# Decoder stack of twelve sublayers on eight cores: first loads split and reordered, context masks built in the second sublayer, a new order of turns

## The chip, the cores and the metric

One Trainium2 chip; the program runs on all eight cores, two of the sixteen sequences on each, with no traffic between cores. The metric is the device time in microseconds of the slowest core; lower is better. Engines are named as in the profile: PE (TensorE), DVE (VectorE), ACT (ScalarE), POOL (GpSimd), SP (SyncE, which here only issues DMAs).

## The reference, cut to what matters

The input x has 16 sequences of 256 tokens of 128 numbers, and each sequence has a context of 64 rows of 128 numbers with a mask of one byte for each row. Four layers of three sublayers are applied, each on the normalised x and added to it:

```
x = x + _L0_attn_ref(_layernorm(x), ...)              # L0a: causal in segments of 64 tokens, 16 heads of 8
x = x + _L0_xattn_ref(_layernorm(x), ctx_1024, ...)   # L0x: 256 tokens against the 64 context rows
x = x + _L0_ffn_ref(_layernorm(x), ...)               # L0f: 16 experts, each takes its own best tokens
x = x + _L1_attn_ref(...)                             # L1a
x = x + _L1_xattn_ref(..., ctx_1024, mask, ...)       # L1x: scores = where(mask, -inf, scores)
x = x + _L1_ffn_ref(...)                              # L1f: quantised
x = x + _L2_attn_ref(...)                             # L2a: 256 x 256, 16 heads
x = x + _L2_xattn_ref(...)                            # L2x
x = x + _L2_ffn_ref(...)                              # L2f: 8 experts of width 512, all computed
x = x + _L3_attn_ref(...)                             # L3a
x = x + _L3_xattn_ref(...)                            # L3x
x = x + _L3_ffn_ref(...)                              # L3f
```

Only L1x uses the mask.

## The kernel before

Each core holds its two sequences as two streams, 0 and 1, which run the same twelve sublayers with buffers of their own (names ending in `_0` and `_1`; `ps` is PSUM). All weights lie in one SBUF tile, `weights_sb`, in groups of columns (`GROUPS`, `LOAD_ORDER`); SP issues one DMA for a group, and an engine waits for a group's semaphore (`K.loaded`). The group `base` holds the identity, the causal masks and, at its end, the tables of the expert sublayer L0f (`slot`, `count`, `spread`): 804 columns, 402 KB. SP's list is written out by hand in `decoder` (L1902 to L1918): x of stream 0, `base`, the bias rows (1024 columns, 512 KB), the weights of L0a (257.5 KB), the selection matrices `heads` (512 KB), x of stream 1 (128 KB), then four small loads of context 0 (two of 32 KB, and the two masks), the weights of L0x, context 1, and the rest in the order of use.

What an engine does for a stream is a Python generator that yields between pieces (`program`, with one function for each sublayer and engine). The order of the work on an engine is then a string of digits (`ORDER`, L1653): a 0 or a 1 advances that stream's generator to its next yield, and a 2 the setup's (`setup_vector` on DVE, `setup_pool` on POOL). The hardware runs each engine's instructions strictly in the order so written, so a wait of one stream also holds what stands behind it from the other.

Three places matter below. First, the start. On DVE a stream's program opens with its norm (L142 to L159), waits for all four context loads and builds the two context masks (L1839, L1840), and only then goes on to L0a, whose `operands` step (L444, L453) makes the low halves of q and k that PE needs for L361. The values of L0a (L205, L207) need the first 256 columns of the bias rows as three bfloat16 parts, which `setup_vector` makes in `split` (L2031 to L2034) after four casts of `base` and one of `spread`:

```
    if kind == "vector":
        eng.wait_ge(context_loaded[n], 16 * 4)
        prepared(eng, "blank")
        nc.vector.tensor_scalar(S.mask_row[:], S.mask_row_u8[:], BIG, None, ALU.mult)
```

Second, the rest of `setup_vector`: one turn with the scaling of two weight groups (L2070 to L2078) and the split of the other 768 bias columns. Third, L2a: a unit of scores is made on PE (L681), DVE takes its maxima (L716), and ACT makes the exponentials (L700, 32 instructions a stream, each followed by a read of its sum). A stream's last exponential is followed by the product with V (L383), the output projection (L398 to L405), the next norm, and ACT's copy of the turned norm (L252), with which L2x begins. In the same way L254 begins the other sublayers, and L417, L425 and L432 copy projections into operands.

Of the kernel before, what the change touches and what calls it, by code (L numbers as in the profile page):

```python
# [24 lines left out]
BIG = -1e30  # L25
# [22 lines left out]
    "base": [("ident", 128), ("guard", 1), ("slot", 1), ("part", 2), ("mask_qk", 64), ("mask_kq", 64),  # L48
             ("count", 32), ("spread", 512)],
# [23 lines left out]
LOAD_ORDER = ["base", "L0a", "L0x", "L3x", "L3f", "L2a", "L0f", "L1a", "L1x", "L2x", "L3a", "L2f"]  # L73

def weight_columns():

    at, where, spans = 0, {}, {}
    for group in LOAD_ORDER:
        start = at  # L80
        for name, n in GROUPS[group]:
            where[group, name] = (at, n)
            at += n
        spans[group] = (start, at)
    return where, spans, at
# [91 lines left out]
def context_tensor(nc, pe, K, S, L, before):  # L177
# [3 lines left out]
    yield  # L181
    pe.wait_ge(V.sem, V.at(before, "x"))
# [659 lines left out]
def l0f_tensor(nc, pe, K, S, L, before):  # L842

    T, V, A, W = S.T, S.V, S.A, K.w
    K.loaded(pe, L)
    pe.wait_ge(A.sem, A.at(before, "xnT"))
# [738 lines left out]
def l3f_vector(nc, dve, link, K, S, L, before):  # L1585
# [38 lines left out]
    for e, r in enumerate(RANKS):  # L1624
# [29 lines left out]
        "0100000100100010001001000010101111000110011000000110101001000101001101000101011101010111011101101101"  # L1654
        "1101110101011010000100000111001100101111101110001100000010101000000000010001011011111010011110111001"
        "1001101110101001001010000011100100110001001001010111010110100110011101010011010101110001100100100010"
        "1111010101100011000000000111001001110010101010100001001110100011110111111011111111111111110101110001"
        "1000101000011001010000100111000010011001001100011100010100111011100101111101111001011011110100111010"
        "0000101011001101101001001000111000110111011101101110010101111000111"
    ),  # L1660
    vector=(
        "2002100010000000010011021211100111111001000202000000100000101110111011001112111011011000011001110111"
        "0001101100011100001010000110011000011000000010110111011100110011111100101001010001010100100001111011"
        "0000000000110110010101011111000110010011000111000110100111000000010101001111011111001010101101100110"
        "1011110010110011001100010111110101111011111101011001000010101000100110100000111011111011111111100000"
        "10001100110000010001101111011111111000001011010011011110101"
    ),
    scalar=(
        "0000010011110000100100000000100011111000001010111111000100000011111001110000111101111111100010110010"
        "0001011100011101011000000011010011000100000011111001101001000011110111101001001001000111010001010001"  # L1670
        "0001000111001011101011101101110011111011011100001100001111000110000000000100100011011011000000100001"
        "1101010001011111111111111111111111111110000010011111101000000000010000000000011000111111001110000011"
        "111011111111111110011011000100101011010111100001010000111100011111001101101101101"
    ),
    gpsimd=(
        "01000111000222222222221112220001110000001111110000000111111100011100011100011100011100110011"
# [7 lines left out]
def decoder(nc, x, ctx, ctx_t, mask_row, mask_col, weights, raw, sel2, upto, causal, heads, out):  # L1684

    where, spans, columns = weight_columns()
    with ExitStack() as stack:
# [3 lines left out]
        def sem(name):  # L1691
            return stack.enter_context(nc.semaphore(name))
# [61 lines left out]
        K.prepared, K.prepares, K.matrices_loaded = prepared, prepares, sem("matrices_loaded")  # L1754

# [9 lines left out]
        for n in range(STREAMS):  # L1765
            S = Stream()
            S.n = n
# [60 lines left out]
        def run(kind, eng, link=None):  # L1828

            def program(S):  # L1830
# [5 lines left out]
                if kind == "vector":  # L1836
                    eng.wait_ge(context_loaded[n], 16 * 4)
                    prepared(eng, "blank")
                    nc.vector.tensor_scalar(S.mask_row[:], S.mask_row_u8[:], BIG, None, ALU.mult)  # L1839
                    link(nc.vector.tensor_scalar(S.mask_col[:], S.mask_col_u8[:], BIG, None, ALU.mult))  # L1840
                before = "start"
                for L in LAYERS:
                    if n == 0 and L == "L0x":
                        if kind == "tensor":
                            yield from setup_tensor(nc, eng, K, S)
                        if kind == "scalar":
                            yield from setup_scalar(nc, eng, K)
# [39 lines left out]
        with nc.Block() as block:  # L1887
            @block.sync
            def _(sp):
# [4 lines left out]
                def load_x(n):  # L1894
                    sp.dma_start(streams[n].x, x[n]).then_inc(x_loaded[n], 16)
# [122 lines left out]
def setup_vector(nc, dve, K, streams, setup_chain, rows_loaded):  # L2018
# [44 lines left out]
    nc.vector.tensor_copy(K.ident_bf[:], K.ident)  # L2063
    K.prepares("vector", nc.vector.tensor_copy(K.spread_bf[:], K.w("base", "spread")), "ident")
# [3 lines left out]

    K.loaded(dve, "L3f")
# [10 lines left out]
    yield  # L2080
    split(1, FIRST_BIASES, BIASES - FIRST_BIASES)
# [164 lines left out]
```

## Time and profile before

| | us |
|---|---|
| three timed runs, median (lowest, highest) | 417.55 (417.52, 428.12) |
| the profiled execution, device time | 417.7 |
| span of its slowest core (5) | 415.1 |
| spans of all eight cores | 410.8 to 415.1 |
| PE, DVE, ACT busy on core 5 | 333.1, 226.5, 188.2 |

### The profile page before, as it was taken

How to read it: one execution, taken by the hardware profiler on the slowest of the kernel's cores; microseconds unless marked ns; L12 is line 12 of the kernel's file. 1: busy time of each engine (PE TensorE's matmuls, PEld its weight loads, DVE VectorE, ACT ScalarE, POOL GpSimd, SP SyncE). 2: the span in 40 equal slices, each digit the busy share in tenths (PEclk: the TensorE clock that was granted, in tenths of full speed). 3: DMA queues.
4: the chain of work that ended last, by engine and by line, in shares of the span. 5: the costliest groups of instructions: out<-in, count | busy, mean ns of one | idle time of the engine just before them, and what ended most of it. 6: DMA issues, size and time to landing. Idle time of an engine off the chain costs nothing.

```text
span 415.1 us, 6522 instructions; the slowest of 8 cores (410.8 to 415.1 us)
## 1 busy us (share of the span) xinstructions
PE 333.1 (80%) x2570; PEld 225.5 (54%) x2570; DVE 226.5 (55%) x642; ACT 188.2 (45%) x452; POOL 34.5 (8%) x54
## 2 busy tenths in 40 slices
PE   0798876989887779848778889999998498887865
PEld 0555443446374446415427679999996243554443
DVE  6563657456545484485796572432217980166453
ACT  1222233242443434489598368546453247543410
POOL 3004810000000010000100100000000000010020
PEclk9999995589997595956976999999999756897955
DMA  7999482000000000000000000000000000000000
GB/s 184 300 339 322 136 320 87 0 3 2 0 2 2 0 2 2 0 1 2 0 0 2 1 2 0 2 0 2 2 0 2 1 2 1 2 2 0 2 0 25
DMA packets 4077, 18.14 MB, mean 44 GB/s; under 512 B 1360, under 2 KB 2384, under 8 KB 3664
## 3 DMA queue, kind: packets, MB, share of 16 engines
q1 hardware_dynamic: 4048, 17.74, 13.5%
q8 instruction: 20, 0.33, 0.3%
q14 instruction: 9, 0.07, 0.1%
HBM read 17.47 MB, written 0.26 MB: 43 GB/s over the span
## 4 chain that ended last, share of the span: by engine, by line
PE 60%; DVE 21%; ACT 10%; issue 4%; DMA 1%; SPq 1%; POOL 1%; POOLq 0%; DVEq 0%; ACTq 0%
PE ps L1433 7%; PE ps L1446 7%; DVE negm L621 5%; PE ps L543 5%; PE ps L527 4%; ACT e L700 3%; PE ps L903 2%; PE ps L1264 2%; DVE negm L716 2%; PE ps L1255 2%; PE ps L1116 2%; PE ps L506 2%; DMA mask_col_u<-in_mask_col 1%; PE ps L555 1%; PE ps L493 1%
## 5 line engine op out<-in xcount | busy, mean ns | idle before, releaser
L173 POOL TENSOR_TENSOR rstd<-mv,neg_half 128x2 f32<-128x2 f32 x24 | 17.1, 713 | 351.7 <-DVE mv L145 316.9
L621 DVE TENSOR_REDUCE negm<-ps 128x8 f32<-128x512 f32 (+2 forms) x48 | 37.4, 815 | 7.6 <-PE ps L499 2.7
L1474 ACT ACTIVATE scratch<-ps,weights_sb 128x256 f32<-128x256 f32 x64 | 26.0, 477 | 21.6 <-PE ps L1446 21.4
L1433 PE MATMUL ps<-weights_sb,scratch 128*128 128x128 f32 x256 | 33.1, 278 | 0.0
L1433 PEld LDWEIGHTS ps<-weights_sb,scratch 128*128 128x128 f32 x256 | 32.0, 191 | 1.3 <-DVE x_sb L1510 0.5
L1446 PE MATMUL ps<-xnT,weights_sb 128*128 128x256 f32 x128 | 31.3, 384 | 0.0
L580 ACT ACTIVATE e<-ps 128x512 f32<-128x512 f32 (+1 forms) x40 | 19.6, 534 | 23.4 <-PE ps L527 12.9
L700 ACT ACTIVATE e<-ps,negm 128x256 f32<-128x256 f32 x64 | 29.4, 486 | 1.6 <-DVE negm L716 1.4
L527 PE MATMUL ps<-operands 32*64 32x256 f16 (+2 forms) x192 | 24.8, 348 | 5.3 <-DVE operands L631 2.6
L1510 DVE SCALAR_TENSOR_TENSOR x_sb<-ps,gate,x_sb 128x128 f32<-128x128 f32 x32 | 9.7, 345 | 30.4 <-PE ps L1435 30.4
L1446 PEld LDWEIGHTS ps<-xnT,weights_sb 128*128 128x128 f32 x128 | 22.9, 190 | 2.5
L493 PE MATMUL ps<-operands 32*128 32x64 f16 (+2 forms) x288 | 19.8, 231 | 4.8 <-DVE operands L449 2.6
L716 DVE TENSOR_REDUCE negm<-ps 128x4 f32<-128x1024 f32 x16 | 19.3, 1220 | 6.2 <-PE ps L681 6.1
L240 PE MATMUL ps<-weights_sb,xn 128*128 128x128 f32 x48 | 11.6, 328 | 11.3 <-DVE xn L159 10.3
L254 ACT ACTIVATE xnT<-ps 128x256 f32<-128x256 f32 x22 | 8.4, 384 | 26.9 <-PE ps L240 26.8
L159 DVE TENSOR_SCALAR xn<-x_sb,mv,rstd 128x128 f32<-128x128 f32 x48 | 14.5, 343 | 8.5 <-POOL rstd L173 8.4
L493 PEld LDWEIGHTS ps<-operands 32*128 32x128 f16 (+1 forms) x288 | 12.3, 103 | 11.7 <-issue 5.3
L527 PEld LDWEIGHTS ps<-operands 32*64 32x64 f16 (+1 forms) x192 | 8.4, 121 | 18.7 <-ACT e L580 7.0
L506 PE MATMUL ps<-ident_h,nm 128*128 128x128 f16 (+1 forms) x72 | 9.1, 303 | 8.6 <-DVE nm L627 8.6
L681 PE MATMUL ps<-operands 32*128 32x256 f16 x64 | 8.0, 354 | 9.5 <-ACT e L700 7.0
L240 PEld LDWEIGHTS ps<-weights_sb,xn 128*128 128x128 f32 x48 | 5.5, 158 | 15.6 <-DMA weights_sb<-in_weights 7.4
L700 ACT ACTIVATION_READ_ACCUMULATOR e<-ps,negm 128x1 f32 x64 | 14.0, 218 | 0.0
(342 smaller groups left out, 732.6 us busy)
## 6 DMA issues: line engine op xcount, KB each, us to landing
weights_sb<-in_weights SPq DMA_DIRECT2D x1, 6536.0 KB, 25.6
weights_sb<-in_weights SPq DMA_DIRECT2D x1, 4116.0 KB, 15.2
weights_sb<-in_weights SPq DMA_DIRECT2D x1, 1890.0 KB, 30.9
weights_sb<-in_weights SPq DMA_DIRECT2D x6, 257.5 KB, 7.6
weights_sb<-in_raw SPq DMA_DIRECT2D x1, 706.0 KB, 5.3
weights_sb<-in_raw SPq DMA_DIRECT2D x1, 512.0 KB, 7.4
heads<-in_heads SPq DMA_DIRECT2D x1, 512.0 KB, 9.3
weights_sb<-in_weights SPq DMA_DIRECT2D x1, 402.0 KB, 6.1
```

The costliest lines, as they stand in the source:

```text
L173: nc.gpsimd.tensor_tensor(S.rstd[:], S.mv[:, 0:TILES, 1], K.neg_half[:], ALU.pow).then_inc(S.G.sem, S.G.hit(L, "rstd"))
L493: ins = nc.tensor.matmul(out, S.qop[r, g * nq + t * P:][:, 0:mq], S.kop[r, g * nk:(g + 1) * nk], start=L != "L0a", stop=L not in ("L0a", " ...
L506: ins = nc.tensor.transpose(S.misc_h[:, g * nq + t * P:][:, 0:mq], S.nm[0:mq, t, g], K.ident_h[0:mq, 0:mq])
L527: ins = nc.tensor.matmul(out, S.kop[r, g * nk + k * P:][:, 0:mk], S.qop[r, g * nq:(g + 1) * nq], start=L != "L0a", stop=L != "L0a")
L543: ins = nc.tensor.matmul(out, values, S.probs((n * SLOTS + j) * kt + k)[:, i * nq:(i + 1) * nq], start=k == 0, stop=k == kt - 1)
L580: nc.scalar.activation(S.probs(u)[:, 0:cols], scores, ACT.Exp, bias=bias, scale=scale)\
L621: nc.vector.tensor_reduce(out, scores, X, ALU.max, negate=True).then_inc(V.sem, V.hit(L, "max", u))
L700: ins = nc.scalar.activation(S.e[:, bank, n * SEQ:(n + 1) * SEQ], S.bank(bank)[:, n * SEQ:(n + 1) * SEQ], ACT.Exp, bias=S.negm[:, t, g, j: ...
L716: nc.vector.tensor_reduce(out, scores, X, ALU.max, negate=True).then_inc(V.sem, V.hit(L, "max", u))
L1433: nc.tensor.matmul(out, S.scratch[:, (e % 2) * 1024 + c * SEQ + t * P:][:, 0:P], W(L, "w2")[:, (e * MOE_C + c) * P:][:, 0:P], start=c == 0 ...
L1446: ins = nc.tensor.matmul(S.bank(n % 3)[:, c * SEQ:(c + 1) * SEQ], W(L, "w1")[:, e * MOE_H + (2 * i + c) * P:][:, 0:P], S.xnT[:], start=Tru ...
L1474: ins = nc.scalar.activation(S.scratch[:, (e % 2) * 1024 + (2 * i + c) * SEQ:][:, 0:SEQ], S.bank(n % 3)[:, c * SEQ:(c + 1) * SEQ], ACT.Gel ...
```

## The change

`base` loses its last three entries to a new group `tables`, so the first weight load falls from 804 to 259 columns (129.5 KB). The bias rows are loaded in two pieces: the first 256 columns (128 KB) and the other 768 (384 KB, with a semaphore of their own). SP's list becomes: x of stream 0, `base`, L0a, `heads`, the first bias columns, x of stream 1, context 0, L0x, context 1, `tables`, the other bias columns, and the rest as before. The two context masks of a stream are built at the start of L0x, not of L0a; PE waits for the context before its first use of it, and before L0f for `sim2`. `setup_vector` gets one more yield, and the cast of `spread` becomes a turn of its own. All four strings of turns are new (of the digits only a line each is shown).

```diff
--- before.py
+++ after.py
@@ -45,8 +45,8 @@
 
 
 GROUPS = {
-    "base": [("ident", 128), ("guard", 1), ("slot", 1), ("part", 2), ("mask_qk", 64), ("mask_kq", 64),
-             ("count", 32), ("spread", 512)],
+    "base": [("ident", 128), ("guard", 1), ("part", 2), ("mask_qk", 64), ("mask_kq", 64)],
+    "tables": [("slot", 1), ("count", 32), ("spread", 512)],
     **{k: [("wq", 128), ("wk", 128), ("wv", 128), ("wo", 128), ("scale", 1), ("bq", 1), ("bk", 1)] for k in MHA},
     "L0f": [("gate", EXPERTS), ("wgu", EXPERTS * 2 * EXP_F), ("wd", EXPERTS * 256),
             ("sg", EXP_F), ("su", EXP_F), ("sd", 256)],
@@ -70,7 +70,7 @@
 }
 RAW_ROWS = sum(n for (_, what), n in RAW.items() if what == "rows")
 RAW_ALL = sum(RAW.values())
-LOAD_ORDER = ["base", "L0a", "L0x", "L3x", "L3f", "L2a", "L0f", "L1a", "L1x", "L2x", "L3a", "L2f"]
+LOAD_ORDER = ["base", "tables", "L0a", "L0x", "L3x", "L3f", "L2a", "L0f", "L1a", "L1x", "L2x", "L3a", "L2f"]
 
 
 def weight_columns():
@@ -82,6 +82,8 @@
             where[group, name] = (at, n)
             at += n
         spans[group] = (start, at)
+    for name, n in GROUPS["tables"]:
+        where["base", name] = where["tables", name]
     return where, spans, at
 
 
@@ -179,6 +181,8 @@
     T, V, A = S.T, S.V, S.A
     K.loaded(pe, L)
     yield
+    if L == "L0x":
+        pe.wait_ge(S.context_loaded, 16 * 4)
     pe.wait_ge(V.sem, V.at(before, "x"))
     nc.tensor.matmul(S.misc[:, 0:KEYS], K.w(L, "wk"), S.ctxT[:, 0:KEYS], start=True, stop=True).then_inc(T.sem, T.hit(L, "k"))
     yield
@@ -843,6 +847,7 @@
 
     T, V, A, W = S.T, S.V, S.A, K.w
     K.loaded(pe, L)
+    K.prepared(pe, "sim2")
     pe.wait_ge(A.sem, A.at(before, "xnT"))
     for t in range(TILES):
         ins = nc.tensor.matmul(S.misc[:, t * EXPERTS:(t + 1) * EXPERTS], S.xnT[:, t * P:(t + 1) * P], W(L, "gate"),
@@ -1651,29 +1656,29 @@
 ORDER = dict(
...
     vector=(
-        "2002100010000000010011021211100111111001000202000000100000101110111011001112111011011000011001110111"
...
+        "2000000221120100000000011111202011111110010010002200020000100001101111110011111110101100110000100111"
...
     gpsimd=(
-        "01000111000222222222221112220001110000001111110000000111111100011100011100011100011100110011"
+        "01000111000222222222111222220001110000001111110000000111111100011100011100011100011100110011"
     ))
@@ -1752,6 +1757,7 @@
             ins.then_inc(prepared_by[kind].sem, prepared_by[kind].hit("setup", *name))
 
         K.prepared, K.prepares, K.matrices_loaded = prepared, prepares, sem("matrices_loaded")
+        K.more_rows_loaded = sem("more_rows_loaded")
 
 
         stage = weights_sb[:, spans[LOAD_ORDER[-1]][0]:]
@@ -1764,7 +1770,7 @@
         streams = []
         for n in range(STREAMS):
             S = Stream()
-            S.n = n
+            S.n, S.context_loaded = n, context_loaded[n]
 
             def tile(name, shape, dt=F32):
                 return sb("%s_%d" % (name, n), shape, dt)
@@ -1833,13 +1839,14 @@
                 if kind == "vector":
                     eng.wait_ge(x_loaded[n], 16)
                 yield from norm(S, "start", kind, eng, link)
-                if kind == "vector":
-                    eng.wait_ge(context_loaded[n], 16 * 4)
-                    prepared(eng, "blank")
-                    nc.vector.tensor_scalar(S.mask_row[:], S.mask_row_u8[:], BIG, None, ALU.mult)
-                    link(nc.vector.tensor_scalar(S.mask_col[:], S.mask_col_u8[:], BIG, None, ALU.mult))
                 before = "start"
                 for L in LAYERS:
+                    if kind == "vector" and L == "L0x":
+                        eng.wait_ge(S.context_loaded, 16 * 4)
+                        prepared(eng, "blank")
+                        nc.vector.tensor_scalar(S.mask_row[:], S.mask_row_u8[:], BIG, None, ALU.mult)
+                        link(nc.vector.tensor_scalar(S.mask_col[:], S.mask_col_u8[:], BIG, None, ALU.mult))
+                        yield
                     if n == 0 and L == "L0x":
                         if kind == "tensor":
                             yield from setup_tensor(nc, eng, K, S)
@@ -1901,15 +1908,17 @@
 
                 load_x(0)
                 load_weights("base")
-                sp.dma_start(stage[:, 0:RAW_ROWS], raw[:, 0:RAW_ROWS]).then_inc(rows_loaded, 16)
                 load_weights("L0a")
                 sp.dma_start(K.heads[:], heads).then_inc(heads_ready, 16)
+                sp.dma_start(stage[:, 0:FIRST_BIASES], raw[:, 0:FIRST_BIASES]).then_inc(rows_loaded, 16)
                 load_x(1)
                 load_context(0)
                 load_weights("L0x")
                 load_context(1)
+                load_weights("tables")
+                sp.dma_start(stage[:, FIRST_BIASES:RAW_ROWS], raw[:, FIRST_BIASES:RAW_ROWS]).then_inc(K.more_rows_loaded, 16)
                 sp.dma_start(stage[:, RAW_ROWS:RAW_ALL], raw[:, RAW_ROWS:RAW_ALL]).then_inc(K.matrices_loaded, 16)
-                for group in LOAD_ORDER[3:-1]:
+                for group in LOAD_ORDER[4:-1]:
                     load_weights(group)
                     if group == "L2a":
                         for dst, src in ((K.upto, upto), (K.causal, causal)):
@@ -2060,12 +2069,15 @@
     nc.vector.tensor_copy(K.ident_h[:], K.ident)
     for dst, n, name in ((K.mask_qk, 4, "mask_qk"), (K.mask_kq, 2, "mask_kq")):
         nc.vector.tensor_copy(dst[:].rearrange("p (n k) -> p n k", n=n), K.w("base", name).unsqueeze(1).to_broadcast([P, n, 64]))
-    nc.vector.tensor_copy(K.ident_bf[:], K.ident)
-    K.prepares("vector", nc.vector.tensor_copy(K.spread_bf[:], K.w("base", "spread")), "ident")
+    K.prepares("vector", nc.vector.tensor_copy(K.ident_bf[:], K.ident), "ident")
+    yield
     dve.wait_ge(rows_loaded, 16)
     split(0, 0, FIRST_BIASES)
     yield
 
+    K.loaded(dve, "tables")
+    nc.vector.tensor_copy(K.spread_bf[:], K.w("base", "spread"))
+    yield
     K.loaded(dve, "L3f")
     nc.vector.tensor_scalar(K.temp_cut[:], K.w("L3f", "temp"), HOTTEST, None, ALU.min)
     K.prepares("vector", nc.vector.tensor_tensor(K.sim2[0:32], K.w("L3f", "sim")[0:32], K.w("L3f", "sim")[0:32], ALU.mult),
@@ -2078,6 +2090,7 @@
         ins = nc.vector.tensor_scalar(K.w("L3x", name), K.w("L3x", name), K.w("L3x", "scale"), None, ALU.mult)
     K.prepares("vector", ins, "scaled")
     yield
+    dve.wait_ge(K.more_rows_loaded, 16)
     split(1, FIRST_BIASES, BIASES - FIRST_BIASES)
     yield
 
```

DVE at the start, from the first norm of stream 0 to its first maxima (`negm_0`); `xn` is a norm's result, `scratch` holds q and k in halves, `biases` the split bias rows. Before:

```order
L2064 CAST spread_bf<-weights_sb 128x512
L2031 CAST weights_sb<-weights_sb 128x256
L2032 SCALAR_TENSOR_TENSOR weights_sb<-weights_sb 128x256
L2033 CAST weights_sb<-weights_sb 128x256
L2034 SCALAR_TENSOR_TENSOR biases<-weights_sb 128x256
L142 BN_STATS stats_1<-x_sb 128x6 x2
L145 BN_AGGR mv_1<-stats_1 128x2 x2
L1839 TENSOR_SCALAR mask_row_0<-mask_row_u8_0 128x64
L1840 TENSOR_SCALAR mask_col_0<-mask_col_u8_0 128x1
L444 SCALAR_TENSOR_TENSOR scratch_0<-ps_0,weights_sb,scratch_0 128x64
L453 SCALAR_TENSOR_TENSOR scratch_0<-ps_0,weights_sb,scratch_0 128x64
L159 TENSOR_SCALAR xn_1<-x_sb,mv_1,rstd_1 128x128 x2
```

And after:

```order
L161 TENSOR_SCALAR xn_0<-x_sb,mv_0,rstd_0 128x128 x2
L448 SCALAR_TENSOR_TENSOR scratch_0<-ps_0,weights_sb,scratch_0 128x64
L457 SCALAR_TENSOR_TENSOR scratch_0<-ps_0,weights_sb,scratch_0 128x64
L2069 CAST ident_h<-weights_sb 128x128
L2071 CAST mask_qk<-weights_sb 128x256
L2071 CAST mask_kq<-weights_sb 128x128
L2072 CAST ident_bf<-weights_sb 128x128
L2040 CAST weights_sb<-weights_sb 128x256
L2041 SCALAR_TENSOR_TENSOR weights_sb<-weights_sb 128x256
L2042 CAST weights_sb<-weights_sb 128x256
L2043 SCALAR_TENSOR_TENSOR biases<-weights_sb 128x256
L144 BN_STATS stats_1<-x_sb 128x6 x2
```

The masks are gone from here, and the low halves of stream 0 (L444 and L453, now L448 and L457) have moved from behind the casts, the split and stream 1's statistics to the place right behind stream 0's norm.

DVE a little later, around the long turn of the setup; `on_0` is stream 0's attention output, `negm_1` stream 1's maxima. Before:

```order
L453 SCALAR_TENSOR_TENSOR scratch_1<-ps_1,weights_sb,scratch_1 128x64
L631 TENSOR_TENSOR operands_0<-ps_0,operands_0 128x256
L2070 TENSOR_SCALAR temp_cut<-weights_sb 128x1
L2071 TENSOR_TENSOR sim2<-weights_sb 32x4
L2077 TENSOR_SCALAR weights_sb<-weights_sb 128x128
```

And after:

```order
L457 SCALAR_TENSOR_TENSOR scratch_1<-ps_1,weights_sb,scratch_1 128x64
L219 COPY vstack_1<-ps_1 64x8x8 x2
L625 TENSOR_REDUCE negm_1<-ps_1 64x4
L2082 TENSOR_SCALAR temp_cut<-weights_sb 128x1
L2083 TENSOR_TENSOR sim2<-weights_sb 32x4
L2089 TENSOR_SCALAR weights_sb<-weights_sb 128x128
```

The long turn, ten instructions with the second split at its end, now stands behind stream 1's values and its first maxima; behind it come stream 0's `rden_0` and `on_0` and the other three maxima of stream 1.

ACT where the exponentials of L2a pass from stream 0 (`e_0`) to stream 1 (`e_1`). Before:

```order
L700 ACTIVATE e_0,den_0<-ps_0,negm_0 128x256 x4
L1160 ACTIVATE weights_sb<-ps_1 128x512
L254 ACTIVATE xnT_1<-ps_1 128x256
L467 ACTIVATE oT_0<-ps_0 128x256
L417 ACTIVATE scratch_1<-ps_1,weights_sb 128x256
L425 ACTIVATE scratch_1<-ps_1,weights_sb 128x256
L432 ACTIVATE operands_1<-ps_1,weights_sb 128x1024
L252 ACTIVATE xnT_0<-ps_0,weights_sb 128x256
L700 ACTIVATE e_1,den_1<-ps_1,negm_1 128x256 x12
```

And after:

```order
L258 ACTIVATE xnT_1<-ps_1 128x256
L704 ACTIVATE e_0,den_0<-ps_0,negm_0 128x256 x4
L421 ACTIVATE scratch_1<-ps_1,weights_sb 128x256
L429 ACTIVATE scratch_1<-ps_1,weights_sb 128x256
L704 ACTIVATE e_0,den_0<-ps_0,negm_0 128x256 x8
L436 ACTIVATE operands_1<-ps_1,weights_sb 128x1024
L471 ACTIVATE oT_0<-ps_0 128x256
L704 ACTIVATE e_1,den_1<-ps_1,negm_1 128x256 x12
L256 ACTIVATE xnT_0<-ps_0,weights_sb 128x256
```

Stream 1's turned norm and two of its three projection copies now lie between stream 0's exponentials, and stream 0's start of L2x (`xnT_0`) has moved behind the first twelve exponentials of stream 1.

## Rows read from the trace of the kernel before

**Rows 1.** The page's busy us of core 5, with share of the span and instructions.

```profile
PE 333.1 (80%) x2570; PEld 225.5 (54%) x2570; DVE 226.5 (55%) x642; ACT 188.2 (45%) x452; POOL 34.5 (8%) x54
```

**Rows 2.** All cores: span, mean granted clock of TensorE.

```profile
core 0: 410.8 us, clock 0.865
...
core 5: 415.1 us, clock 0.841
```

**Rows 3.** Stretches of core 5: length, busy PE, PEld, DVE, ACT, POOL; clock, DMA.

```profile
168.00:175.00 7.00, 6.08 (x44) 4.01 (x36) 3.45 (x10) 3.12 (x7) 0.63 (x1) 1.00 0.00 0
...
203.00:210.00 7.00, 3.76 (x21) 1.24 (x19) 6.65 (x10) 5.47 (x19) 0.69 (x1) 1.00 0.00 0
...
308.00:315.00 7.00, 7.00 (x53) 6.42 (x52) 2.10 (x7) 2.86 (x7) 0.00 (x0) 1.00 0.00 0
```

**Rows 4.** The chain that ended last, first microseconds: start, us, what.

```profile
7.01 6.04 DMA mask_col_u<-in_mask_col
...
13.72 0.23 PE ps L361
```

**Rows 5.** SP's timeline: start of each issue, its us, what.

```profile
1.62 0.42 SPq L1904 DMA_DIRECT2D weights_sb<-in_raw  x1
...
2.56 0.43 SPq L1906 DMA_DIRECT2D heads<-in_heads  x1
```

**Rows 6.** DMA issues of the page: KB, us from issue to landing.

```profile
weights_sb<-in_raw SPq DMA_DIRECT2D x1, 512.0 KB, 7.4
heads<-in_heads SPq DMA_DIRECT2D x1, 512.0 KB, 9.3
```

**Rows 7.** PE's timeline at the start: start, us, what, idle before and releaser.

```profile
10.44 0.69 PE L337 MATMUL ps<-xnT,weights_sb 128*128 128x64 f32 x2 [2.38 <-DMA weights_sb<-in_weights]
...
15.32 0.48 PE L205 MATMUL ps<-weights_sb,xnT 128*64 128x64 f32 x4
...
39.90 0.40 PE L344 MATMUL ps<-scratch,heads 128*128 128x256 f16 x1 [0.59 <-DVE scratch L444]
```

**Rows 8.** DVE's timeline at the start.

```profile
7.27 0.23 DVE L2060 CAST ident_h<-weights_sb 128x128 f16<-128x128 f32 x1
...
7.89 0.42 DVE L2064 CAST spread_bf<-weights_sb 128x512 bf16<-128x512 f32 x1
...
9.08 0.29 DVE L2031 CAST weights_sb<-weights_sb 128x256 bf16<-128x256 f32 x1 [0.78 <-DMA weights_sb<-in_raw]
...
10.26 0.48 DVE L2034 SCALAR_TENSOR_TENSOR biases<-weights_sb 128x256 bf16<-128x256 bf16 x1
...
21.45 0.14 DVE L2070 TENSOR_SCALAR temp_cut<-weights_sb 128x1 f32<-128x1 f32 x1
...
24.32 1.02 DVE L2034 SCALAR_TENSOR_TENSOR biases<-weights_sb 128x768 bf16<-128x768 bf16 x1
...
31.55 0.28 DVE L649 TENSOR_TENSOR x_sb<-ps,x_sb 64x128 f32<-64x128 f32 x1 [0.49 <-PE ps L405]
...
49.70 0.28 DVE L649 TENSOR_TENSOR x_sb<-ps,x_sb 64x128 f32<-64x128 f32 x1 [1.45 <-PE ps L405]
```

**Rows 9.** ACT's timeline: the start, and L2a's passage from stream 0 to stream 1.

```profile
8.10 0.39 ACT L254 ACTIVATE xnT<-ps 128x256 f32<-128x256 f32 x1 [6.09 <-PE ps L240]
11.17 0.31 ACT L417 ACTIVATE scratch<-ps,weights_sb 128x64 f16<-128x64 f32 x1 [2.69 <-PE ps L337]
...
197.86 0.22 ACT L700 ACTIVATION_READ_ACCUMULATOR e<-ps,negm 128x1 f32 x1
...
203.34 1.11 ACT L432 ACTIVATE operands<-ps,weights_sb 128x1024 f16<-128x1024 f32 x1 [2.10 <-PE ps L362]
205.37 0.56 ACT L252 ACTIVATE xnT<-ps,weights_sb 128x256 f32<-128x256 f32 x1 [0.91 <-PE ps L240]
206.20 0.47 ACT L700 ACTIVATE e<-ps,negm 128x256 f32<-128x256 f32 x1 [0.27 <-DVE negm L716]
...
209.36 0.50 ACT L700 ACTIVATE e<-ps,negm 128x256 f32<-128x256 f32 x1
```

More of the change, by code:

```diff
@@ L1653 @@
     tensor=(
[L1654 to L1658, printed above, removed]
@@ L1659 @@
-        "0000101011001101101001001000111000110111011101101110010101111000111"
+        "0010000000000101001000111001011010011001100000100111101000100111000100011010110010101110111110011011"
+        "1001110101101010001100000011001010101111101110100000101001010000001001001100101101011010111100111011"
+        "0110111100101011001000101001100011000100010111001001100101101100011100111010010011010001010011011110"
+        "1101101101110111100001110100010101110011001111111110101111111100000000000110000011000101110001100010"
@@ L1660 @@
+        "1001101000101000101100000101010001001101000100111100010011100111010111110001111101110011011110011010"
+        "0001001110110011100001010000111100110010111011101110010101111000111"
     ),
     vector=(
-        "2002100010000000010011021211100111111001000202000000100000101110111011001112111011011000011001110111"
-        "0001101100011100001010000110011000011000000010110111011100110011111100101001010001010100100001111011"
-        "0000000000110110010101011111000110010011000111000110100111000000010101001111011111001010101101100110"
@@ L1665 @@
-        "1011110010110011001100010111110101111011111101011001000010101000100110100000111011111011111111100000"
-        "10001100110000010001101111011111111000001011010011011110101"
+        "2000000221120100000000011111202011111110010010002200020000100001101111110011111110101100110000100111"
+        "1010100110110001001100101001100100101100010000000011110111101111111100110010000001101110111000111000"
+        "0100101000000100110010001111100110011110000111000010100001110011000110010110100111111111110011110011"
@@ L1667 @@
+        "1101011100011001111011010111000001010011000001101011101000001100101100010000000101111101111111111100"
+        "001010100110010000000011100111111111110000011011001101011110110"
     ),
     scalar=(
-        "0000010011110000100100000000100011111000001010111111000100000011111001110000111101111111100010110010"
-        "0001011100011101011000000011010011000100000011111001101001000011110111101001001001000111010001010001"
-        "0001000111001011101011101101110011111011011100001100001111000110000000000100100011011011000000100001"
@@ L1672 @@
-        "1101010001011111111111111111111111111110000010011111101000000000010000000000011000111111001110000011"
-        "111011111111111110011011000100101011010111100001010000111100011111001101101101101"
+        "0000001000101011110010000000100000110100111110111101000000000111001110100111110011100111100110110010"
+        "0001110000111101100110000011010101001100000011010111000110111010011110100111000011010001010011000011"
+        "0010100110011100000110111110011101010111011001110000110011111011110110001100000001101100111101111110"
@@ L1674 @@
+        "1111000111011110000000100000110100101101100010110110110000001000000000000000111111111000010011000101"
+        "101101111101111011111101100001001101111010110000000010111100111111001010110101110"
     ),
     gpsimd=(
-        "01000111000222222222221112220001110000001111110000000111111100011100011100011100011100110011"
+        "01000111000222222222111222220001110000001111110000000111111100011100011100011100011100110011"
     ))
```

## The prediction

> **What bounds the kernel now.** I read the busy time of the page first: PE works 333.1 us, 80% of the slowest core's span, and no other engine comes near [rows 1]. Then the cores: they run the same instructions, yet core 0 ends after 410.8 us at a mean granted clock of 0.865 and core 5 after 415.1 us at 0.841 [rows 2]. So 4.3 us of the metric is nothing but where TensorE runs at 1.2 GHz and where at 2.4. Then the stretches [rows 3]: late in L2f PE is busy 7.00 of 7.00 us at clock 1.00, and nothing but less work shortens that; around L2a it is busy 3.76 of 7.00 while DVE works 6.65. The program is a row of such stages, and two streams fill each other's gaps, so what a change is worth is read stage by stage. Last I read the chain that ended last: it begins with a DMA of a mask that takes 6.04 us to land at 13.05 us, and PE's first head product (L361) starts only at 13.72 [rows 4]. The reader is to see there that PE does almost nothing for the first 13 us, and that the last thing waited for is not a weight.
>
> **The start: loads and masks.** The mask step stands on DVE ahead of the low halves of q and k, so L0a waits for data that only L0x and L1x need. The change takes it away; what is late next has to be found link by link.
>
> Stream 0's turned norm is out of ACT at 8.10 + 0.39 = 8.49 us [rows 9], and PE's projections (L337) then wait for L0a's weights until 10.44 [rows 7]. These lie behind 128 KB of x, 402 KB and 512 KB: 1,299.5 KB with their own. Now 515 KB do. The 512 KB of bias rows were issued at 1.62 and landed 7.4 us later, at 9.02, with 1,042 KB through; `heads` at 2.56 + 9.3 = 11.86, with 1,811 KB [rows 5, 6]. That is 769 KB in 2.84 us, 271 KB per us. Counting back, L0a's weights land at about 7.1, `heads` at 9.0, the first biases at 9.4. None is late any more: L337 starts at 8.5, 1.9 us earlier. ACT's first copy of q (L417) came 0.73 us behind L337 [rows 7, 9] with a second copy right behind, so the low halves end on DVE near 10.3 and L361 starts near 10.1 instead of 13.72.
>
> Next is a wait that the change itself makes. The casts and the split now stand behind the low halves on DVE. The casts took 7.89 - 7.27 = 0.6 and the split 10.74 - 9.08 = 1.7 us [rows 8], so the biases are ready at about 12.7, and L205, which needs them, moves from 15.32 [rows 7] to 12.7: 2.6 us of the 3.6 are left. Behind the split on DVE queue stream 1's first norm and the cast of `spread` (0.42), then stream 0's maxima, which costs some 0.4 more.
>
> Then the long turn of the setup: on DVE it took from 21.45 to 25.34 [rows 8], 3.9 us. It is moved behind stream 1's first maxima, which come at about 24.5, and holds back stream 0's output and stream 1's other maxima until 28.4 or 28.9. By a count of what stands behind it, the x update of stream 0 ends L0a near 31.3, against 31.55 before [rows 8]: at this point 0.3 us is left of the gain. The other side is that all setup is then paid, and PE's queue holds one score unit of stream 1 less ahead of stream 0's next norm; the masks, two short steps for each stream, lie in L0x beside PE's work. Counting on through L0x, L344 comes near 38.5, not 39.90 [rows 7]: 1.4 earlier; and stream 1's output of L0a, whose `on` now stands ahead of two of stream 0's maxima, updates x near 45.6, not 49.70 [rows 8]: 4.1 earlier. The bounds are 0.3 and 4.1; I take 2.5 us, near the mean of the two streams, since PE serves both.
>
> Against splitting speaks the Trainium skill, "DMA: Bandwidth & Descriptors", section "Anatomy of one DMA — SWDGE (gpsimd) path": a DMA has a fixed cost of about 2.0 us, nearly all of it until completion. If loads paid that one behind another, the two more loads of this change would cost 4 us by that page of the skill (an estimate), and the start would gain nothing. The rows do not bear it out for a queue that is kept full: two loads completed within the 2.84 us in which 769 KB went through, and SP takes 0.42 us for an issue [rows 5, 6].
>
> **L2a: from stream 0 to stream 1.** Here the new turns move most. ACT ends stream 0's exponentials at 197.86 + 0.22 = 198.08 and begins stream 1's at 206.20: 8.1 us [rows 9]. Between them lie stream 1's norm copy, three projection copies and stream 0's L252. Now only L432 (1.11) and a copy of 0.38 are left there, and what follows L432 until the first exponential: 206.20 - 203.34 = 2.9 us. The gap shrinks by 5.2, but the three copies of stream 1, 0.39 + 0.47 + 0.47 = 1.3, lie among stream 0's exponentials: stream 1 starts 3.9 us earlier. Stream 0 pays. Its L252, at 205.37 and ahead of stream 1's first exponential, now stands behind twelve of them, at (209.36 - 206.20) / 7 = 0.45 each: 198.08 + 1.3 + 2.9 + 5.4 = 207.7, 2.3 later. Both streams' L2x and L2f then share PE, which is busy throughout at the end of L2f [rows 3]: work of stream 1 that comes 3.9 us earlier fills gaps that stood open around 203 to 210. The bounds are 3.9 gained and 2.3 lost; nearer the gain, because PE has 3.2 of 7.0 us free there: I take 2.0 us.
>
> **The rest.** The waits for `sim2`, for the context on PE, and for `tables` cost nothing: `sim2` is made within the long turn, some 30 us before L0f, and `tables` lands near 12, before DVE gets to the cast at about 15. The cover would be gone if those loads came 3 us later. All other turns moved too; their sum I take as 0, with 2.1 us either way, half of what the clock makes between cores of one program [rows 2].
>
> **The sum.** 415.1 - 2.5 - 2.0 = 410.6 us of span, and 2.6 around it: 413.2. The profiled execution took 417.7, 0.15 above the median of the runs, so against the median I say 413.0.
>
> **Rivals.**
> - *Both gains pass whole.* If stream 1 alone sets the end, 4.1 and 3.9 count: 407.1 + 2.6 = 409.7. For it: stream 1 is behind stream 0 in every sublayer. Against it: what PE does is the same, and in L2f it is full.
> - *The start is lost in the setup turn.* If the 0.3 us at the end of L0a is what lasts: 415.1 - 0.3 - 2.0 + 2.6 = 415.4. For it: DVE would work without a break from about 24.5 to 31.3. Against it: the setup is then behind both streams.
> - *The new turns do not do what they are searched for.* Every shift is given back at the next wait: 417.7. For it: where PE is full an earlier start of one stream only waits.
> - *Slower: stream 0's L2x sets the pace.* The place is ACT in L2a, the price the 2.3 us by which L252 is later. It decides if L252 starts later than 205.4 and PE waits for it. With the 1.4 of stream 0's start that is 415.1 - 1.4 + 2.3 + 2.6 = 418.6. PE would then also run dry where it now holds 2.4 GHz with 3.76 us busy [rows 3]; two stretches of 7 us at 1.2 GHz would take 0.017 off the mean clock, and the cores pay 4.3 us for 0.024, so 3.1 more: 421.7. I put it at 420, the middle.
>
> **How the numbers follow.** The forecast, 410.5 to 416 and most likely 413.0, has 0.45; both gains whole 0.22, the start lost 0.12, nothing left 0.08, slower 0.13. The range of 8 in 10 is 408.3 to 419.0: it holds the bounds of the terms, save the far ends of the first and last rival. Two per cent, about what a measurement of this kernel can tell from no change, is 8.4 us: under 409.2 lie nearly half of the first rival and a little of the forecast, together 0.16; above 425.9 only a tail of the last, 0.02; 0.82 between.
>
> **What would show it.** Right: L341 (then L337) near 8.5 us with no wait for a DMA, L365 near 10.1, L209 near 12.7 with DVE's split as its releaser; stream 0's x at about 31.3 and stream 1's near 45.6; ACT's gap between the streams' exponentials in L2a about 3 us. Wrong: a wait for `tables` or `heads` in the first 16 us; a gap on ACT in L2a as long as before; L256 later than 205.4 with PE idle behind it; a lower mean clock on the slowest core than 0.841; or L2f's full stretch no earlier than now.

## The result, and the profile after

| | before | after |
|---|---|---|
| device time, median of the runs, us | 417.75 | 424.82 |
| ratio, 95% interval | | 1.0175 (1.0153 to 1.0197) |
| profiled execution, us | 417.7 | 424.53 |
| slowest core: span, mean granted clock | 415.1, 0.841 | 422.0, 0.830 |

The change makes the kernel slower by 1.75%, where 413.0 us was forecast, and 424.82 lies above the range. In some executions the cores of one die stand at a lower clock and take some per cent longer; the medians of times count these, the ratios here and below leave them out, so comparisons go by the ratios. PE is busier than in [rows 1] though its instructions are as many, and the cores are slower than in [rows 2] as a group. The page's busy line, and the cores:

```profile
PE 342.1 (81%) x2570; PEld 228.1 (54%) x2570; DVE 226.4 (54%) x642; ACT 185.5 (44%) x450; POOL 34.4 (8%) x54
```

```profile
core 4: 418.4 us, clock 0.841
...
core 7: 422.0 us, clock 0.830
```

The start came as worked out. PE's timeline of core 7, which answers to [rows 4, 7], and DVE's, which answers to [rows 8]:

```profile
8.62 0.66 PE L341 MATMUL ps<-xnT,weights_sb 128*128 128x64 f32 x2 [0.56 <-ACT xnT L258]
...
10.01 0.23 PE L365 MATMUL ps<-scratch,heads 128*128 128x64 f16 x1 [0.30 <-DVE scratch L448]
...
12.71 0.48 PE L209 MATMUL ps<-weights_sb,xnT 128*64 128x64 f32 x4 [1.66 <-DVE biases L2043]
```

```profile
15.28 0.43 DVE L2079 CAST spread_bf<-weights_sb 128x512 bf16<-128x512 f32 x1 [0.61 <-DMA weights_sb<-in_weights]
...
31.66 0.28 DVE L653 TENSOR_TENSOR x_sb<-ps,x_sb 64x128 f32<-64x128 f32 x1 [0.18 <-PE ps L409]
...
45.86 0.28 DVE L653 TENSOR_TENSOR x_sb<-ps,x_sb 64x128 f32<-64x128 f32 x1
```

So did the passage of L2a on ACT, which answers to [rows 9]:

```profile
198.82 0.24 ACT L704 ACTIVATION_READ_ACCUMULATOR e<-ps,negm 128x1 f32 x1
...
201.82 0.48 ACT L704 ACTIVATE e<-ps,negm 128x256 f32<-128x256 f32 x1 [0.51 <-DVE negm L720]
...
207.53 0.57 ACT L256 ACTIVATE xnT<-ps,weights_sb 128x256 f32<-128x256 f32 x1
```

The gap is 201.82 - 199.06 = 2.8 us, stream 1's first exponential comes 4.4 us earlier, stream 0's L256 2.2 later. And yet the time went up, so I looked for where the gain is given back. A sublayer of a stream ends with the DVE instruction that adds to `x_sb`; read on every core, these ends give three marks (medians of eight cores, us):

| | first L2x ends (stream 0's) | L2f ends (both) | tail: L2f to the last x | last x |
|---|---|---|---|---|
| before | 235.9 | 314.1 | 97.3 | 411.5 |
| after | 242.0 | 315.1 | 103.4 | 418.3 |

From the first L2x to the end of L2f: 78.2 us before, 73.1 after. So the 7 us are +6.1 in stream 0's way to the end of L2x, -5.1 in L2f, and +6.1 in the tail. The stretches of each slowest core, as in [rows 3] (the columns are the same, the clock third from the end): L2f, then L3a, L3x, L3f and the whole tail. After:

```profile
243.30:316.40 73.10, 70.46 (x499) 65.14 (x498) 21.30 (x80) 36.01 (x82) 2.09 (x3) 1.00 0.00 1
316.40:372.80 56.40, 45.04 (x364) 22.53 (x362) 30.29 (x52) 26.11 (x46) 1.39 (x2) 0.76 0.00 1
372.80:400.00 27.20, 22.45 (x211) 13.56 (x211) 15.40 (x41) 9.78 (x20) 1.39 (x2) 0.65 0.01 1
400.00:419.80 19.80, 14.19 (x47) 9.83 (x46) 9.69 (x58) 2.01 (x6) 2.12 (x3) 0.50 0.02 7
316.40:419.80 103.40, 81.67 (x620) 45.92 (x618) 55.37 (x148) 37.91 (x72) 4.90 (x7) 0.68 0.01 2
```

Before:

```profile
237.40:315.60 78.20, 76.82 (x533) 69.88 (x532) 29.48 (x95) 43.09 (x91) 2.09 (x3) 1.00 0.00 1
315.60:370.40 54.80, 42.09 (x368) 21.80 (x366) 30.78 (x53) 25.88 (x46) 1.39 (x2) 0.78 0.01 1
370.40:394.10 23.70, 18.59 (x210) 11.49 (x208) 14.98 (x40) 9.78 (x20) 1.39 (x2) 0.86 0.01 1
394.10:413.00 18.90, 13.25 (x48) 8.91 (x47) 9.70 (x57) 2.01 (x6) 2.12 (x3) 0.55 0.02 7
315.60:413.00 97.40, 73.93 (x621) 42.20 (x618) 55.46 (x149) 37.67 (x72) 4.90 (x7) 0.76 0.01 2
```

I call the stretch from the end of L2f to the last x the tail. The reader is to see that DVE and ACT do the same work in both tails (55.4 and 37.9 us busy, 55.5 and 37.7), that PE is busy 7.7 us longer with as many instructions, and that the granted clock is 0.68 and not 0.76. A stretch of length t with mean clock m stood 2 t (1 - m) at 1.2 GHz: about 66 us after and 47 before.

### The profile page after: what moved, and what is told of

The parts are those of the page before. It is cut to its first block, busy times and chain, and to the rows that moved or that the text cites. A ratio compares the mean times of both kernels' runs of the same rounds, so it can differ in the third digit from the quotient of the medians.

```text
span 422.0 us, 6522 instructions; the slowest of 8 cores (418.4 to 422.0 us)
## 1 busy us (share of the span) xinstructions
PE 342.1 (81%) x2570; PEld 228.1 (54%) x2570; DVE 226.4 (54%) x642; ACT 185.5 (44%) x450; POOL 34.4 (8%) x54
## 3 DMA queue, kind: packets, MB, share of 16 engines
q1 hardware_dynamic: 4336, 17.74, 13.5%
## 4 chain that ended last, share of the span: by engine, by line
PE 59%; DVE 23%; ACT 12%; issue 5%; POOL 1%; POOLq 0%; DVEq 0%; ACTq 0%
PE ps L1438 7%; PE ps L1451 6%; PE ps L547 6%; DVE negm L625 5%; PE ps L531 3%; ACT e L704 3%; PE ps L908 2%; PE ps L341 2%; ACT e L584 2%; PE ps L497 2%; PE ps L510 2%; DVE negm L720 2%; PE ps L1240 2%; PE ps L408 1%; PE ps L1121 1%
## 5 line engine op out<-in xcount | busy, mean ns | idle before, releaser
L244 PE MATMUL ps<-weights_sb,xn 128*128 128x128 f32 x48 | 12.6, 354 | 11.3 <-DVE xn L161 10.7
L510 PE MATMUL ps<-ident_h,nm 128*128 128x128 f16 (+1 forms) x72 | 8.2, 282 | 9.3 <-DVE nm L631 9.3
L547 PE MATMUL ps<-e,vstack 128*32 128x256 f32 (+1 forms) x128 | 12.9, 554 | 2.4 <-ACT e L584 2.4
L448 DVE SCALAR_TENSOR_TENSOR scratch<-ps,weights_sb,scratch 128x256 f16<-128x256 f32 (+1 forms) x12 | 5.4, 449 | 16.7 <-ACT scratch L421 16.6
```

Source lines behind the costliest of these rows:

```text
L244: ins = nc.tensor.transpose(S.bank(2)[:, t * P:(t + 1) * P], S.xn[:, t], K.ident)
L547: ins = nc.tensor.matmul(out, values, S.probs((n * SLOTS + j) * kt + k)[:, i * nq:(i + 1) * nq], start=k == 0, stop=k == kt - 1)
```

## The experiments

The marks of all runs (medians of the eight cores of each profile; "first L2x" is the end of stream 0's, "time" is the median of the runs, the ratio is to before on the same chip; e2 is used by its time alone). An order that is put together keeps each source's own order within its sublayers.

| run | first L2x | L2f ends | tail | time | ratio, 95% interval |
|---|---|---|---|---|---|
| e1_edits | 237.0 | 315.3 | 97.3 | 420.44 | 1.0096 (1.0059 to 1.0133) |
| e2_turns | – | – | – | 427.35 | 1.0261 (1.0223 to 1.0298) |
| e3_new_head_old_tail | 241.0 | 314.1 | 102.6 | 422.78 | 1.0159 (1.0110 to 1.0209) |
| e4_old_head_new_tail | 237.6 | 315.8 | 97.1 | 420.66 | 1.0100 (1.0062 to 1.0138) |
| e5_new_to_L0x | 234.0 | 312.2 | 97.4 | 416.64 | 0.9976 (0.9956 to 0.9997) |
| e6_new_to_L1a | 237.7 | 315.9 | 97.4 | 422.18 | 1.0091 (1.0067 to 1.0115) |
| e7_new_to_L1f | 236.0 | 314.3 | 102.2 | 422.75 | 1.0126 (1.0108 to 1.0144) |
| e8_L3a_scores_twice | 241.3 | 314.4 | 101.8 | 426.72 | 1.0211 (1.0181 to 1.0240) |
| d2_after_plus_0.9us | 242.1 | 316.1 | 97.8 | 424.04 | 1.0164 (1.0141 to 1.0188) |
| d3_after_plus_1.3us | 241.6 | 316.0 | 100.7 | 423.34 | 1.0158 (1.0142 to 1.0174) |
| d5_after_plus_2.2us | 241.8 | 317.1 | 101.5 | 426.58 | 1.0218 (1.0177 to 1.0260) |
| b1_before_plus_0.4us | 233.5 | 312.1 | 99.1 | 419.22 | 1.0050 (1.0030 to 1.0069) |
| f2_new_L2a_to_L2f | 243.6 | 316.7 | 104.6 | 427.08 | 1.0243 (1.0219 to 1.0268) |
| f3_new_L1x_L1f | 238.9 | 317.1 | 99.7 | 423.75 | 1.0141 (1.0094 to 1.0188) |
| f4_new_to_L0f | 232.5 | 310.7 | 97.3 | 416.52 | 0.9977 (0.9961 to 0.9994) |

**Edits or turns, head or tail.** The first theory was that the new turns from L3a on cost the tail's 6 us.

```diff
 e1: loads, masks, waits: after    turns: before
 e2: loads, masks, waits: before   turns: after
 e3: loads, masks, waits: after    turns: after to L2f, before from L3a
 e4: loads, masks, waits: after    turns: before to L2f, after from L3a
```

> The new loads, masks and waits with the order of turns of the kernel before (each mask turn and the two new setup turns stand right beside the turns they were part of). Theory (the loss is in the new turns from L3a on): the start's gain passes in part, 414.5 to 417.5 us, 415.2 if the forecast's start term of 2.5 us was right. Rival A (the edits themselves cost time): above 419. Rival B (whatever shifts the phase of the clock loses as much): anywhere from 412 to 424, with the tail from the end of L2f longer than the 97.4 us of before by as much as the time.

> The loads, masks and waits of the kernel before with the new order of turns. Theory: it loses what the changed kernel loses and has no early start: 424 to 428 us, its tail from the end of L2f near 103 us. Rival A (the edits cost): 417 to 419.

> The changed kernel, with its new turns up to the end of L2f and the turns of the kernel before from L3a on. Theory: L2f ends at 315 to 316.5 us as in the changed kernel, the tail falls from 103.5 to about 97.5, and the time to 418 to 420 us. Rival B (the clock's phase, not the order): the tail stays above 101, the time above 422.

> The changed kernel, with the turns of the kernel before up to the end of L2f and the new turns from L3a on. Theory: the tail is near 103 us as in the changed kernel, the time 420 to 424 us. Rival B: the tail is 97 to 99 us, the time 415 to 418.

The theory fell, though e2 came as it said. With the old turns of the tail it is still 102.6 us long, with the new ones behind an old head 97.1: its order does not make its length. And the edits alone are slower than before, so they do not gain by themselves. The place, on DVE of core 5 in e1:

```profile
13.71 0.43 DVE L2079 CAST spread_bf<-weights_sb 128x512 bf16<-128x512 f32 x1 [3.83 <-DMA weights_sb<-in_weights]
14.06 0.48 DVE L144 BATCH_NORM_STATS2 stats<-x_sb 128x6 f32<-128x128 f32 x2
14.57 0.26 DVE L147 BATCH_NORM_AGGREGATE mv<-stats 128x2 f32<-128x9 f32 x2
14.75 0.24 DVE L448 SCALAR_TENSOR_TENSOR scratch<-ps,weights_sb,scratch 128x64 f16<-128x64 f32 x1
```

The old order has the cast of `spread` ahead of stream 0's low halves; `tables` now lands at 13.7 us, so L448 waits longer than it did for the masks. The loads pay only with turns that take the cast away from there: with the new turns the old loads cost 1.0261 against 1.0175.

**Where the new turns stop paying.**

```diff
 e5: turns: after to L0x, before from L0f
 e6: turns: after to L1a, before from L1x
 e7: turns: after to L1f, before from L2a
 f2: as e5, but after in L2a, L2x, L2f
 f3: as e5, but after in L1x, L1f
 f4: turns: after to L0f, before from L1a
```

> The changed kernel with its new turns up to the end of L0x and the turns of the kernel before from L0f on. Theory (the start gains, the new turns of the middle give it back): the first x of L0a at 31.4 and 45.6 us, L2f ends 1 to 4 us earlier than before on every core, the tail is the 97.3 us of before, and the time is 413 to 416. Rival (the edits cost as in the first experiment, wherever the turns come from): 418 to 421.

> The changed kernel with its new turns up to the end of L1a and the turns of the kernel before from L1x on. At the cut stream 0 is 2 us and stream 1 is 4.9 us ahead of before. Theory: both keep it, L2f ends 2 to 5 us earlier, tail 97.3, time 411 to 415. Rival (where PE is full an earlier start only waits, so nothing arrives at the end of L2f): 416 to 418.

> The changed kernel with its new turns up to the end of L1f and the turns of the kernel before from L2a on. At the cut stream 0 is 3.3 us behind and stream 1 is 15.2 us ahead of before. Theory (the new turns of L2a to L2f give it back and bring the lower clock in the tail): L2f ends at 310 to 313, tail 97 to 99, time 411 to 416. Rival (it is lost by L1f already, where stream 0 fell behind): L2f ends at 314 to 318, time 417 to 424.

> The changed kernel with its new turns up to L0x, the turns of the kernel before for L0f to L1f, the new turns for L2a to L2f, and those of before from L3a on. Beside the run with new turns up to L0x alone (L2f ends at 312.2 us in the middle of the cores) it differs in L2a to L2f only. The forecast's second term: L2f ends 2.0 us earlier, near 310. Theory now (the passage on ACT comes as forecast, but PE in L2f takes both streams' work however it is shared): 312 to 313.5. The tail, by where the clock's last rise lies, is 97 or 101 to 103 us.

> The same with the new turns for L1x and L1f instead of L2a to L2f. Theory (stream 0 falls behind in the new L1x, by 4.8 us, and what stream 1 gains there waits): L2f ends 2 us later than 312.2, near 314, with no more low clock before it than 60 to 82 us. Rival (the loss of 2 us comes from the new turns of L0f and L1a): 312 to 312.5.

> The changed kernel with its new turns up to the end of L0f and those of before from L1a on. Theory: L0f gives and takes nothing, L2f ends at 312 to 313, time as with the new turns up to L0x, 415 to 418. Rival (the new L0f shifts the clock's falls in L1a to L2a and brings more of them): low clock before the end of L2f above 80 us on most cores, L2f ends at 314 to 316.

e5 and f4 came near the theory: the start's gain arrives at the end of L2f, 1.9 and, with the new L0f, 3.4 us in the median of the cores (f4's mark lies 1.3 us ahead of what was expected, and e5's time 0.6 us above). Both are faster than the kernel before by 0.2%, which the intervals just tell from nothing. Their times fall short of the marks (by the ratios both are 1.0 us under before), because the slowest of eight cores sets them, and the slowest gain least. Cores that stood equally long at 1.2 GHz before the end of L2f show it: at 61 us L2f ends at 312.0 before, 309.6 in e5 and 308.6 in f4, at 82 us at 315.3, 314.6 and 314.5. So part of f4's 3.4 is the clock: four of its cores are at 61 us, and three of before. Both numbers of e6 and those of f2 missed, e7's rival held, and f3's loss was 4.9 us, not 2. e6's cores stood 79 to 89 us at 1.2 GHz ahead of that mark, against 61 to 82 before, and at 82 us its L2f ends at 314.8 and 316.2, no earlier than before: its loss up to there goes with the clock.

What orders all of them is the mark that I had not watched: L2f ends 78.2 us (on every core) after the first stream's L2x wherever L2a to L2f run in the old order, and 73.1 (on every core) wherever they run in the new one. PE is busy 76.8 of the 78.2 us, and 70.5 of the 73.1. So L2f's end moves with the end of stream 0's L2x, the stream that is ahead. That stream 0 alone sets it is argued and not shown: stream 1's L2x ends 36.8 us behind it in the old order and 11.8 in the new, again on every core, so that no run moves one without the other. In e5, with the old L1x, stream 0 ends L1x at 145.6; in f3, with the new L1x, at 152.9, and L2x at 238.9 instead of 234.0. In f2 the new L2a and L2x alone take stream 0's L2x from 234.0 to 243.6 and stream 1's from 270.8 to 255.4. L2f then saves 5.1, and 4.5 us of loss are left. Behind the new L1x and L1f the same turns lose less: L2f ends at 314.3 in e7, where they are old, and at 315.1 in the changed kernel. In neither place do they gain.

Taken in the changed kernel's own order, stream 0's L2x ends at 234.0 with new turns up to L0x (e5), at 232.5 up to L0f (f4), 237.7 up to L1a (e6), 236.0 up to L1f (e7) and 242.0 with L2a and L2x as well; before it was 235.9. What the start gains is lost by L1f, and the 6.1 us come in L2a and L2x. The single parts do not add up: at the end of L2f they make -1.9 (e5), -1.5 more (f4), +4.9 (f3) and +4.5 (f2), together +6.0, where +1.0 was measured.

**The clock.** e3 and e4 left the tail to TensorE's clock: among the cores of e4, which run the same instructions, tails are 97.1 us at a mean clock of 0.77 and 101.1 at 0.69. To tell cause from companion I added work, first much of it in L3a, inside the tail, then a little in L2f, ahead of it.

```diff
-        for n, (t, g), j in [(n, at, j) for n, at in enumerate(blocks) for j in js]:
+        for n, (t, g), j in [(n, at, j) for n, at in enumerate(blocks) for j in js] * (2 if L == "L3a" else 1):
```

> The changed kernel with each first score product of L3a (L497) issued twice into the same place, so that the result is the same and PE has 256 more small products while DVE's maxima set the pace. Theory (the tail is long because TensorE stands at 1.2 GHz there): the low clock of 27.3 us within L3a shrinks, and the tail shrinks by about 0.3 us for each us less of it, by 2 to 8 us: time 417 to 423. Rival (the order of the work is what costs, the clock only follows): PE's added work, 256 products at 0.1 to 0.2 us, is 26 to 52 us, partly beside DVE, and the time rises to 426 to 440.

The time came at the low end of the rival's range (426.7), while the tail shrank by 1.6 us in the median and not by 2 to 8. But one program gave tails from 98.8 us (clock 44 us at 1.2 GHz) to 107.0 (72 us), which an order alone does not do. That is about 0.3 us for each us of low clock, but the added work blurs it.

```diff
-            for c in range(2):
+            for c in [0, 1] + [1] * (2 if S.n == 1 and n == 10 else 0):
```

(the 2 is 3 in d3 and 5 in d5; in b1 it is 1, in the kernel before)

> The same with 2 more products, 0.89 us. Theory: the clock falls 12.6 us after the end of L2f; in other runs tails of 97 went with 11.9 to 12.3 us and tails of 101 to 104 with 13.5 to 13.8, so this lies between, and the tail is either 97 to 98 or 101 to 103, not 103.4 on all cores. Rival: tail 103.4, time 425.7.

> The changed kernel with 3 more products of 0.445 us on PE in L2f of stream 1 (the same product of its expert 5 issued again into the same place): 1.33 us of useless work where PE is full. Theory (the tail is long because TensorE's clock falls at an unlucky moment, and the moments at which it can change do not move with the work): L2f ends 1.3 us later, the clock then falls 12.2 us after that end as in the kernel before, not 13.5 us, the low clock in the tail falls from 66 towards 48 us, the tail from 103.4 to 97 to 99 us on most cores, and their spans from 420 to 416. Rival (the new order itself makes the tail long, the clock follows the work): tail 103.4, everything 1.3 us later, time 426.

> The same with 5 more products, 2.22 us. Theory: the fall comes 11.3 us after the end of L2f, another pattern again, tail between 97 and 104; with the two other lengths the tail does not grow in step. Rival: tail 103.4, time 427.

> The kernel before with 1 more product in the same place, 0.445 us. In all runs so far the tail was 97 us where L2f ended 90.1 to 90.4 us after TensorE's last rise to 2.4 GHz, and 101 to 103 us where it ended 90.7 to 95.5 us after it. Theory: here it ends 90.6 to 90.8 us after it, the tail jumps from 97.4 to 101 to 103 us on most cores, and the time rises by 4 to 6 us, to 421 to 424. Rival: the tail stays 97.4, the time rises by 0.4 us to 418.

d2 settles it. L2f ends 0.9 us later after the first L2x, 74.0 us, as the work costs; the tail falls from 103.4 to 97.8 on seven of eight cores, whose spans are 414.6 to 416.7. Its core 0 (L3a, L3x, L3f, whole tail), and below it the tail of core 5, which stayed long:

```profile
315.40:371.50 56.10, 44.55 (x365) 22.41 (x362) 30.34 (x53) 25.92 (x46) 1.39 (x2) 0.76 0.00 1
371.50:394.40 22.90, 17.60 (x210) 10.88 (x210) 15.18 (x41) 9.78 (x20) 1.39 (x2) 0.93 0.01 1
394.40:413.30 18.90, 13.27 (x48) 8.92 (x47) 9.71 (x58) 2.01 (x6) 2.12 (x3) 0.55 0.02 7
315.40:413.30 97.90, 75.42 (x621) 42.20 (x618) 55.24 (x149) 37.71 (x72) 4.91 (x7) 0.76 0.01 2
```

```profile
315.80:419.30 103.50, 81.77 (x621) 45.97 (x618) 55.45 (x149) 37.91 (x72) 4.90 (x7) 0.68 0.01 2
```

One program, one execution: 5.6 us for a clock of 0.68 in place of 0.76, that is about 66 in place of 47 us at 1.2 GHz, some 0.3 for each. That the clock leads and the work follows is seen on the same two cores, 12.8 to 13.5 us behind the end of L2f and 61.4 to 67.4 us behind it, first core 0, then core 5:

```profile
328.20:328.90 0.70, 0.27 (x4) 0.00 (x0) 0.70 (x1) 0.00 (x0) 0.00 (x0) 0.50 0.00 0
376.80:382.80 6.00, 3.91 (x72) 2.62 (x76) 4.79 (x11) 2.77 (x5) 0.00 (x0) 1.00 0.00 0
```

```profile
328.60:329.30 0.70, 0.20 (x4) 0.00 (x0) 0.70 (x1) 0.00 (x0) 0.00 (x0) 1.00 0.00 0
377.20:383.20 6.00, 4.62 (x56) 3.12 (x56) 3.77 (x10) 1.91 (x4) 0.00 (x0) 0.50 0.00 0
```

Counted from the end of L2f, every instruction of PE, DVE, ACT and POOL starts within 0.01 us of the same time on both cores for 26 us; in these the clock falls after 12.7 us on core 0 and after 13.6 on core 5. Only then does core 5 fall behind, by 0.4 us on ACT at 27 us, 2.0 at 72 us and 5.6 at 81 us. In the changed kernel the fall comes after 13.5 to 13.7 us on the six cores with tails of 101.7 to 103.5. At the clock of before the new tail is 97.9 us against 97.4, so its order costs 0.5 us and the clock the rest.

The metric hardly shows it (1.0164 against 1.0175), since one or two of the eight cores stay near 421 us in each execution. And the changed kernel is not always on the long pattern: in its other three executions 8 of 24 cores end after 414.5 to 415.7 us and the rest after 419.4 or more, while with the 0.9 us added 20 of the 24 behind its ratio end by 416.7. d3 and d5 lie between, with cores at 97.1 and at 102.4, and at 97.1 and 101.5: the tail does not grow in step with the work added. d3's "97 to 99 on most cores" missed, as three of eight have it. Nor does the first fall fix the length: after 12.3 us it goes in d5 with 97.1 us on one core and 101.4 on two. In b1 four of the eight cores jump from 97.4 to 101.1 to 103.2 us, four stay at 97.1, and the time rises by 2 us where 0.4 were added and 4 to 6 expected; the cores that jumped ended L2f at 310.6 to 311.5, the others at 312.8 to 313.9.

## Why the prediction was wrong, point by point

- *The start.* Each link came within 0.6 us: L341 8.62 (8.5), L365 10.01 (10.1), L209 12.71 behind the split (12.7), the two x 31.66 and 45.86 (31.3 and 45.6), L348 39.1 (38.5). The term of 2.5 us is 1.9 by e5 at the end of L2f and 1.0 in the time. One cost put at nothing was not quite: `tables` landed at 15.28 and not near 12, and made DVE wait 0.61 us on the slowest core (0.2 on three others, nothing on four).
- *The passage of L2a.* The local numbers came: gap 2.8 (2.9 to 3), stream 1 4.4 earlier (3.9), L256 at 207.53 (207.7). The step that failed is "nearer the gain, because PE has 3.2 of 7.0 us free there". The free time on PE was there, but it did not bring the end of L2f forward: the term of -2.0 is +4.5 by f2, and +0.8 behind the new L1x and L1f (the changed kernel beside e7), since stream 0 paid 9.6 and 6.0 us by the end of its L2x, not 2.3, and the 15 to 19 us that stream 1 had gained by then saved only 5.1 in L2f.
- *The slower rival* named that mechanism, and the first half of its condition was met (L256 later than 205.4); for the second, PE waiting for it, there is little, as PE stood idle for 0.23 us ahead of L2x's first product. Its price was too small: it counted 2.3 us at one instruction, and stream 0's L2x ends 6.1 later, by e7 all of it in L2a and L2x. No term had the new L1x, which with L1f and without the other new turns costs stream 0 4.9 us there (f3). Its clock price was sought in L2a; but up to the end of L2f the cores stood 72 to 75 us at 1.2 GHz, within the 61 to 82 of before, and it is the tail that pays.
- *The rest, put at 0 with 2.1 either way*, is a miss of 6.1 us, the whole of the rise but for 1.0: the tail is 6.1 us longer, about 5.6 of it clock. I had read the cores' 4.3 us as a spread that moves by itself. It is a set of patterns, and a new order of the work ahead of the tail can put most cores on a longer one.
- Of the signs of being wrong four came: a wait for `tables`, L256 later than 205.4, a clock of 0.830 under 0.841, and L2f ending no earlier than before.
- By the sum of the marks: 6.1 - 5.1 + 6.1 = 7.1 us; the time rose by 424.82 - 417.75 = 7.07.

Left open: which turns of L1x, L2a and L2x make stream 0 late, and how the pattern of a new program could be told ahead of a run. Whether some order keeps the new L2f without the long tail was not tried.

## What to carry to other kernels

Before pricing an earlier start, find the stretch where one engine is full, ask which event opens it, and count only what moves that event; here it moved with the leading stream's L2x, and 19 us gained by the other stream bought 5. Where a tail has gaps on TensorE, price its clock as a set of patterns with steps of some us, and test a change with a harmless shift of under 1 us beside it, core by core: if the cores' times jump by more than the shift, so much of the gain or loss is the pattern's and not the change's.

## What the runs showed of the hardware

Useless work of 0.9 us made seven of eight cores faster than any core of the profiled execution without it (spans of 414.6 to 416.7 against 418.4 to 422.0), because TensorE's low clock in the tail fell from about 66 to 47 us. On two cores of that run whose work stays within 0.01 us of each other for 26 us, the clock fell 0.9 us apart, and the tails came out at 97.9 and 103.4 us. The Trainium skill, "TensorE: Matmul & The Clock Gate", section "What's actually happening", says that the window by which the clock is granted is free-running and does not reset when a kernel starts. The trace is in line with that: the moment of the fall differs between the two cores and the work up to it does not. Its section "HAM oscillation — how this bites in real kernels" reckons half of the throttled time as lost. Here the loss was less, about 0.3 us for each us within d2 (0.22 in e4, 0.37 in b1); PE is busy in only 73.9 of the 97.4 us of this tail before. Between such stretches the machine is exact: the 78.2 us from the first L2x to the end of L2f hold within 0.1 us over the eight cores of eight kernels.
